# Six jobs instead of four in Strassen form, and the down product four chunks behind instead of eleven

## The edit

Jobs 10 to 15 are done in Strassen form (12 steps) instead of jobs 12 to 15 (8 steps). Down stays 11 chunks behind up to chunk 10; from chunk 11 to 17 two down chunks follow each chunk, and from then on down is 4 chunks behind. Mixing of a group starts one job earlier, its operations are put at other chunks, and its two final additions are done in the first chunks of the next job. The bias is added in place. The layer norm of one half of the first pair of jobs has buffers of its own. The sums of weights on GpSimd are divided in two parts, and the preparation of the next pair of jobs on ScalarE is spread over three steps. Stores come at the end of the queue.

```diff
-    MIX_JOB = [3, 4, 5, 6, 7, 8, 9, 10]
+    MIX_JOB = [2, 3, 4, 5, 6, 7, 8, 9]
...
-    NJC = 12
+    NJC = 10
     KC = NJC * NC
-    NP = 8
+    NP = 12
+    NS = NP // 4
+    LAG_LATE = 4
+    def downs_at(K):
+        if K < LAG:
+            return []
+        return [2 * (K - LAG), 2 * (K - LAG) + 1] if K < 2 * LAG - LAG_LATE else [K - LAG_LATE]
+    DOWN_NEXT = KC - LAG_LATE
+    D_SLOTS = [(1, 1, 1, 1), (0, 0, 0, 1), (0, 1, 0, 1), (0, 1, 0, 1), (0, 1, 1, 1), (0, 1, 1, 2), (1, 1, 1, 1),
+               (0, 1, 1, 1), (1, 1, 1, 2), (0, 1, 1, 1), (1, 1, 0, 1), (0, 1, 0, 1)]
+    EVICT_IN = {1: NJC - 1, 5: NJC, 7: NJC + 1, 9: NJC + 2}
...
 @block.tensor, direct chunks
-                if K >= LAG:
-                    down(K - LAG)
+                for K_down in downs_at(K):
+                    down(K_down)
...
 @block.scalar, Strassen steps (placed by step of four and by place in the step)
+                if (q, place) == (0, "copies_up"):
+                    sc.wait_ge(xl_ready, XU * i)
+                    sc.wait_ge(s_ready, 4 * i)
+                    normalise(MIX, B_LN[i], GROUPS[i][1], first)
+                if (q, place) == (1, "copies_gate"):
+                    normalise(MIX, B_LN[i], GROUPS[i][1], second)
+                if (q, place) == (1, "tile"):
+                    normalise(PREP, NJC + i, GROUPS[i][0], first)
+                if (q, place) == (1, "copies_up"):
+                    normalise(PREP, NJC + i, GROUPS[i][0], second)
...
-            sc.wait_ge(x_mix, NGRP)
+            sc.wait_ge(mixu_summed, NGRP)
...
 @block.vector, direct chunks
+                if c == 4 and j >= 2:
+                    evict_down(j - 1)
+                if c == 0 and g is not None and g >= 1:
+                    mix_add_scans(g - 1)
+                if c == 2 and g is not None and g >= 1:
+                    mix_add_x(g - 1)
+                if j == NJC - 1:
+                    for u in {2: (A22, S1), 4: (A11, A12), 5: (S3, S2, S4)}.get(c, ()):
                         x_unit_lo(dve, u)
...
+                if j == NJC - 2 and c == 0:
+                    dve.wait_ge(x_mix, GROUPS[0][1] + 1)
+                    layer_stats(XTRA, GROUPS[0][1])
+                    mean_var(XTRA, 0)
-                if c == 3 and j >= 2:
-                    evict_down(j - 2)
-                if c == (6 if j == 1 else 4) and 1 <= j < NJC - 1 or K == 5:
+                if c == (6 if j == 1 else 5) and 1 <= j < NJC - 1 or K == 5:
                     split_hi(j + 1)
...
 @block.vector, Strassen steps
+                if v == 0:
+                    mix_add_scans(NGRP - 1)
+                if v in EVICT_IN:
+                    evict_down(EVICT_IN[v])
...
+                    mix_add_x(NGRP - 1)
+                i = v // 4 + 1
+                if v % 4 == 0 and i < NS:
+                    dve.wait_ge(x_mix, GROUPS[i][1] + 1)
+                    layer_stats(MIX, GROUPS[i][1])
+                    mean_var(MIX, B_LN[i])
```

More of the change, by code:

```diff
@@ L62, in macaron_kernel @@
     HT = TT // 2
-    PREP, MIX = 0, 1
-    MIX_JOB = [3, 4, 5, 6, 7, 8, 9, 10]
+    PREP, MIX, XTRA = 0, 1, 2
+    MIX_JOB = [2, 3, 4, 5, 6, 7, 8, 9]
     MIX_OF = {j: g for g, j in enumerate(MIX_JOB)}
@@ L132, in macaron_kernel @@
         wn = sb("wn", [P, 2, NC, D])
-        mixp, mixu, mixv, mixx = (wn[:, a, TT * b:TT * b + TT, :] for a in range(2) for b in range(2))
+        mixp, mixu, mixv, xn_x = (wn[:, a, TT * b:TT * b + TT, :] for a in range(2) for b in range(2))
         bias = sb("bias", [P, D])
[L135 to L140, removed]
+        stats = sb("stats", [P, 3, TT, 6])
+        mv = sb("mv", [P, 3, TT, 2])
+        ve = sb("ve", [P, 3, TT])
+        nmean = sb("nmean", [P, 3, TT])
+        rstd = sb("rstd", [P, 3, TT])
+        nmr = sb("nmr", [P, 3, TT])
         mhalf = sb("mhalf", [P, TT])
@@ L155, in macaron_kernel @@
         coli = sb("coli", [P, P], I32)
-        par = sb("par", [P, P], I32)
-        part = sb("part", [P, P], I32)
+        par = xs0[:, 0, 0, 0:2 * P].bitcast(I32)
+        part = xs0[:, 0, 1, 0:2 * P].bitcast(I32)
         had = sb("had", [P, P])
@@ L197, in macaron_kernel @@
         Tf = wn8[:, 4:8].rearrange("p t (q f) -> p t q f", q=4)
-        S_OF = {S1: wn8[:, 0], S2: wn8[:, 1], S3: wn8[:, 2], S4: wn8[:, 3]}
+        wb6 = wb[:, :, :, :, :].rearrange("p a b c d -> p (a b c d)").rearrange("p (u s) -> p u s", u=6)
+        S_OF = [{S1: a[:, 0], S2: a[:, 1], S3: a[:, 2], S4: a[:, 3]} for a in (wb6, wn8, wn8)]
+        xn_of = [xn[:, PREP], xn[:, MIX], xn_x]
         p5c = {GATE: wn8[:, 4], UP: wn8[:, 5]}
@@ L218, in macaron_kernel, with x_source @@
         sils = [sil[:, i] for i in range(NB)] + [silx[:, :]]
[L220 to L224, removed]
+        XS_OF.append(XS_OF[0])
+        GROUPS = [(2 + 2 * i, 3 + 2 * i) for i in range(NS)]
+        B_KIND = [XTRA] + [MIX] * (NS - 1)
+        B_LN = [0] + [NGRP + i for i in range(NS - 1)]
+        def x_source(i, u):
+            if u in S_OF[i]:
+                return S_OF[i][u].rearrange("p (t k) -> p t k", t=TT)
+            k, half_d = {A11: (PREP, 0), A12: (PREP, 1), A22: (B_KIND[i], 1)}[u]
+            return xn_of[k][:, :, P * half_d:P * half_d + P]
         def w_block(kind, v, name, h):
@@ L314, in macaron_kernel @@
         x_mix = sem("x_mix")
-        stats_ready = [sem("stats_ready_prep"), sem("stats_ready_mix")]
-        mv_ready = [sem("mv_ready_prep"), sem("mv_ready_mix")]
+        stats_ready = [sem("stats_ready_prep"), sem("stats_ready_mix"), sem("stats_ready_xtra")]
+        mv_ready = [sem("mv_ready_prep"), sem("mv_ready_mix"), sem("mv_ready_xtra")]
         xhl_ready = sem("xhl_ready")
-        ln_small = [sem("ln_small_prep"), sem("ln_small_mix")]
+        ln_small = [sem("ln_small_prep"), sem("ln_small_mix"), sem("ln_small_xtra")]
         bias_added = sem("bias_added")
@@ L420, in _ @@
                 transpose_unit(XU + u)
-            for j in range(NJC - 1, NJ - 1):
+            store(NJC - 1)
+            store(NJC)
+            sp.wait_ge(step4_done[GATE], 4)
+            sp.wait_ge(step4_done[UP], 4)
+            for u in range(XU):
+                transpose_unit(2 * XU + u)
+            for j in range(NJC + 1, NJ - 1):
                 store(j)
@@ L492, in mix_bias @@
                 pool.wait_ge(x_ffn, g * TT + TT)
-                pool.wait_ge(x_mix, g)
-                pool.tensor_tensor(mixx, xs[:, g, :, :],
+                pool.wait_ge(xn_ready[MIX], g * TT + TT)
+                pool.tensor_tensor(xs[:, g, :, :], xs[:, g, :, :],
                                    bias[:, :].unsqueeze(1).to_broadcast([P, TT, D]), ALU.add).then_inc(bias_added, 1)
@@ L523, in w_combos, with half_rows, x_first_sum, x_other_sums @@
                         .then_inc(wT_lo, 1)
-            def x_combos(i):
-                pool.wait_ge(x_mix, NGRP)
-                pool.wait_ge(xl_ready, XU * i)
-                pool.wait_ge(xn_ready[PREP], (NJC + i + 1) * TT)
[L530 to L536, removed]
+            def half_rows(k, h):
+                return xn_of[k][:, :, P * h:P * h + P]
+            def x_first_sum(i):
+                if i:
+                    pool.wait_ge(x_mix, NGRP)
+                if i == 2:
+                    pool.wait_ge(xl_ready, XU * i)
+                b = B_KIND[i]
+                pool.wait_ge(xn_ready[b], (B_LN[i] + 1) * TT)
+                pool.tensor_tensor(x_source(i, S1), half_rows(b, 0), half_rows(b, 1), ALU.add).then_inc(s_ready, 1)
+            def x_other_sums(i):
+                pool.wait_ge(xn_ready[PREP], (NJC + i + 1) * TT)
+                pool.tensor_tensor(x_source(i, S3), half_rows(PREP, 0), half_rows(B_KIND[i], 0), ALU.subtract)\
                     .then_inc(s_ready, 1)
                 pool.wait_ge(s_ready, 4 * i + 1)
-                pool.tensor_tensor(x_source(S2), x_source(S1), half_rows(PREP, 0), ALU.subtract).then_inc(s_ready, 1)
+                pool.tensor_tensor(x_source(i, S2), x_source(i, S1), half_rows(PREP, 0), ALU.subtract)\
+                    .then_inc(s_ready, 1)
                 pool.wait_ge(s_ready, 4 * i + 3)
-                pool.tensor_tensor(x_source(S4), half_rows(PREP, 1), x_source(S2), ALU.subtract).then_inc(s_ready, 1)
+                pool.tensor_tensor(x_source(i, S4), half_rows(PREP, 1), x_source(i, S2), ALU.subtract)\
+                    .then_inc(s_ready, 1)
             for j in range(NJC):
                 g = MIX_OF.get(j)
+                if j == NJC - 2:
+                    ln_scalars(XTRA, 0)
                 if 1 <= j:
@@ L548, in _ @@
                     w_combos(0, UP)
+                    w_combos_lo(0, UP)
+                    w_combos(1, GATE)
                 if j == 2:
-                    w_combos(1, GATE)
+                    w_combos_lo(1, GATE)
+                if j == NJC - 1:
+                    x_other_sums(0)
                 if g is not None:
                     ln_scalars(MIX, g)
```

(102 more changed lines are left out.)

15 lines of the change are left out of this document (6 added, 9 removed).

## What the kernel has to compute

```python
x = x + 0.5 * ffn(layernorm(x))                 # x is 16 x 256 x 256, f32
x = x + (layernorm(x) @ (Wr + Wc) + bias)       # Wr, Wc: decays along a row, done as scans
x = x + 0.5 * ffn(layernorm(x))

def ffn(x):                                     # hidden 256, inner 1024
    x = fwht(x * SU_ug) / 64
    up   = x @ W_up.T   * (Wscale_ug[:1024] * 64)
    gate = x @ W_gate.T * (Wscale_ug[1024:] * 64)
    x = fwht(silu(gate) * up * SU_dp) / 64
    return x @ W_down.T * (Wscale_dp * 64)
```

## Baseline

| | us |
|---|---|
| median of 3 runs | 531.63 (531.60 to 531.65) |
| profiled execution, own time | 531.64 |
| its span in the trace | 529.9 |
| TensorE matmul busy | 517.8 (98%) |
| VectorE busy | 396.6 (75%) |
| ScalarE busy | 261.6 (49%) |
| GpSimd busy | 183.0 (35%) |

### One profiled run, no edit

One profiled execution on the slowest core, in us unless ns is written; L12 is line 12 of the kernel. 1 busy time (PEld: TensorE's weight loads), 2 busy tenths in 40 slices (PEclk: granted clock), 3 DMA queues, 4 the chain that ended last, 5 costly groups with the idle time before them and its releaser, 6 DMA issues.

```text
span 529.9 us, 8357 instructions
## 1 busy us (share of the span) xinstructions
PE 517.8 (98%) x3166; PEld 313.3 (59%) x3166; DVE 396.6 (75%) x700; ACT 261.6 (49%) x460; POOL 183.0 (35%) x191
## 2 busy tenths in 40 slices
PE   8999998999999999999999999999989899999997
PEld 7444465556566565655656656566555455566686
DVE  8987685746988979698896969879665668565552
ACT  3896653546244353525436353452753965544510
POOL 1877396535243141524314143342501550000000
PEclk9999999999999999999999999999999999999999
DMA  7802010201102010110201101030261054000012
GB/s 264 333 1 41 0 26 17 40 1 22 20 1 40 2 37 4 21 22 1 41 1 21 19 6 36 1 79 1 63 117 41 1 84 97 0 8 35 0 41 81
DMA packets 45041, 22.06 MB, mean 42 GB/s; under 512 B 38828, under 2 KB 41672, under 8 KB 45000
## 3 DMA queue, kind: packets, MB, share of 16 engines
q1 hardware_dynamic: 45000, 21.52, 15.8%
HBM read 7.88 MB, written 4.19 MB: 23 GB/s over the span
## 4 chain that ended last, share of the span: by engine, by line
PE 80%; DVE 9%; ACT 4%; issue 3%; POOL 2%; DMA 1%; SPq 0%; DVEq 0%; ACTq 0%; POOLq 0%
PE Dn L692 24%; PE G L675 13%; PE U L675 13%; PE T L675 11%; PE U L716 5%; PE G L716 5%; PE T L716 4%; DVE a L1226 2%; ACT xn L819 1%; DVE xhl L1123 1%; PE Dn L709 1%; PE T L692 1%; PE G L692 1%; ACT sil L1004 1%; DVE wn L1284 1%
## 5 line engine op out<-in xcount | busy, mean ns | idle before, releaser
L692 PE MATMUL Dn<-wdn,act 128*128 128x256 f16 x1272 | 156.2, 273 | 1.1 <-DVE wdn L1100 0.6
L952 ACT ACTIVATE act<-a 128x512 f16<-128x512 f32 x116 | 73.2, 631 | 163.0 <-DVE a L1226 152.2
L692 PEld LDWEIGHTS Dn<-wdn,act 128*128 128x128 f16 x1272 | 124.2, 98 | 38.7 <-issue 1.4
L675 PE MATMUL G<-xT,wug 128*128 128x512 f16 x402 | 98.1, 379 | 2.8 <-DMA xT<-xhl 1.8
L1231 DVE SCALAR_TENSOR_TENSOR act<-act,a 128x512 f16<-128x512 f16 x116 | 100.5, 867 | 0.1
L675 PE MATMUL U<-xT,wug 128*128 128x512 f16 x402 | 97.7, 379 | 0.0
L1226 DVE SCALAR_TENSOR_TENSOR a<-U,beta,sil 128x512 f32<-128x512 f32 x67 | 49.9, 745 | 48.8 <-ACT sil L1004 27.7
L675 PE MATMUL T<-xT,wug 128*128 128x512 f16 x348 | 79.8, 379 | 0.0
L675 PEld LDWEIGHTS U<-xT,wug 128*128 128x128 f16 x402 | 39.3, 98 | 47.2
L675 PEld LDWEIGHTS G<-xT,wug 128*128 128x128 f16 x402 | 38.9, 98 | 39.8 <-DMA xT<-xhl 2.8
L1004 ACT ACTIVATE sil<-G,sug 128x512 f32<-128x512 f32 x67 | 45.5, 679 | 21.3 <-PE G L675 21.3
(11 more groups left out here) (208 smaller groups left out, 631.7 us busy)
## 6 DMA issues: line engine op xcount, KB each, us to landing
xs<-in_L_attn_x_dram SPq DMA_DIRECT2D x7, 512.0 KB, 11.5
out_dram<-xs SPq DMA_DIRECT2D x14, 256.0 KB, 2.0
wn<-in_L_ffn_W_up_dram SPq DMA_DIRECT2D x4, 256.0 KB, 5.3
wn<-in_L_ffn_W_gate_dram SPq DMA_DIRECT2D x4, 256.0 KB, 5.5
wds<-in_L_ffn_W_down_dram SPq DMA_DIRECT2D x2, 512.0 KB, 7.3
xs<-in_L_attn_x_dram SPq DMA_DIRECT2D x2, 256.0 KB, 3.0
out_dram<-xs SPq DMA_DIRECT2D x4, 128.0 KB, 1.9
xT<-xhl SPq DMA_TRANSPOSE x23, 3.0
```

The lines of the kernel that those rows point to most:

```text
L675: mm = pe.matmul(banks[bank_of(K)][:, :], wug[:, kind, w, kb, c * P:(c + 1) * P], xT[:, fs, h, :, kb, :], start=(n == 0), stop=(n == 5))
L692: mm = pe.matmul(into[t // 2][:, (t % 2) * D:(t % 2 + 1) * D], acts[SLOT_OF[K]][:, a, t * P:(t + 1) * P], wdn[:, c, w, :], start=(c == 0 a ...
L952: sc.activation(acts[SLOT_OF[K]][:, HI], a32[:, N % NB, :], ACT.Copy, scale=1.0 / LO_UP)\
```

## Measured

Run time went up by 2.4%.

| | before | after |
|---|---|---|
| median | 531.63 us | 544.42 us (543.68 to 544.68) |
| span of the profiled execution | 529.9 us | 542.6 us |
| TensorE busy, matmuls started | 517.8, 3166 | 516.6, 3142 |
| VectorE busy | 396.6 | 413.6 |
| GpSimd busy | 183.0 | 208.7 |

The ratio is 1.0239 (95% interval 1.0224 to 1.0254): 12.8 us slower, where 525.9 us was predicted.

A forecast was written before the change was run, and what follows sets the result against it. TensorE was taken to bound the kernel: 531.6 us, less 5.2 for matmuls removed, less 3 for waits removed, plus 2.5 for waits added, gave 525.9 us, in 523.3 to 529.3.

The forecast's parts named there:

- 24 matmuls fewer, -5.2 us: Up and gate: four more Strassen steps of 42 matmuls instead of 48 save 24, at 0.216 us per 512 columns, 5.2 us.
- The 1.8 us wait for job 2's transpose: TensorE before job 2: about 2.6 us more of its work after the split of the rows should remove this wait.
- The 1.3 us wait for the first units: TensorE at the start of the Strassen part: the wait for the last transposed units was kept, 1.3 us.
- The 1.4 us wait for ScalarE's copy of an up bank: ScalarE's layer norm for the next pair of jobs comes in halves, so this wait should go, or most of it.
- Waits added, 2.5 us: 1.5 us of stall in job 9 from VectorE's waits for ScalarE, plus 1 us in Strassen steps 0 and 1.
- VectorE's load in job 9: 27.4 us a job, less 2.9 for the split it lacks, plus 6.2 for subtractions, is 30.7 us of 31.
- the seven subtractions of the first units: VectorE in job 9, beside a whole mixing: 3 x 1.17 + 4 x 0.69 = 6.2 us.
- The way to the other side: VectorE becomes the limit from job 8 into step 3; a backlog of some 9 us, not hidden by three banks, gives 532.5 us.
- the 0.06 for slower by over 0.2%: Chance given to a slower kernel, beside 0.90 for faster by over 0.2% and 0.04 for within 0.2%.

## Review

### Why the prediction was wrong

The main cause: in each mixing job GpSimd's operations hold operations of VectorE, and the changed kernel has neither their old harmless place for the bias nor the room to absorb the rest. VectorE falls behind, TensorE waits for its evictions and for the first Strassen copies, and its clock is lower behind two of these waits. With GpSimd's two weightings and bias cut to a quarter of their width (the rest of these sums left out), and nothing of VectorE's or ScalarE's work changed, the changed kernel took 527.3 us instead of 544.4; the same cut moved the kernel before from 531.7 to 531.1 us only. VectorE waited for no result of GpSimd between 100 and 360 us, so it is the hold that the cut takes away, and not a late result.

Point by point:

- 24 matmuls fewer, -5.2 us: right. TensorE started 3142 matmuls after 3166, and the cut kernel, 3.8 us faster than the kernel before with the same cut, fits: its waits from 60 us on are 6.5 us against 5.6, so 5.2 - 0.9 = 4.3 us were to be seen.
- The 1.8 us wait for job 2's transpose goes: right. The 1.3 us wait for the first units was to stay: it went too, also in the kernel with GpSimd cut, where no longer wait stands in its place. The 1.4 us wait for ScalarE's copy of an up bank was to go: it did not, such waits became 2.5 us.
- Waits added, 2.5 us: this is the step that failed. VectorE's load in job 9, the last direct job, was put at 30.7 us of 31 and rightly called full, but 1.5 us of stall was taken for it, and 1 us for the first Strassen steps; for the other direct jobs nothing was taken. Measured were 10.5 us for evictions, 3.4 us for the first copy, 2.7 and 2.5 us for additions and copies in the Strassen steps, and 3.3 us of lost clock. The load was also added up from durations of the kernel before, where a low-part operation took 0.89 us on average between 100 and 360 us. These durations hold GpSimd's interference as that kernel laid it out. With the bias put back to back with the first weighting (GpSimd busy without a pause from 237.3 to 242.9 us) one such operation a job took 2.83 us instead of 0.68, and the average rose to 1.15 us: some 2 us a job on an engine that by the count had 3.6 us to spare in a plain mixing job and 0.3 in job 9. The whole diff showed this move of the bias. One term erred to the other side: the seven subtractions of the first units were put at 6.2 us from durations that GpSimd had lengthened, and took 4.7 us.
- The way to the other side was named: VectorE the limit from job 8 on, with a backlog of 9 us and 532.5 us (532.4 by its own terms). That is within 0.2% of the kernel before, so the 0.06 for slower by over 0.2% stood for something worse that was not named. Its direction was right; its start and its price were not. TensorE waited 0.7 us for an eviction as early as 120 to 140 us, VectorE was busy for 19.96 of 20 us from 240 us on (the border of jobs 6 and 7), and with four Strassen jobs instead of six, where the last mixing and the first units lie in different jobs, the kernel still took 540.7 us.

The place where TensorE waits was not the cause. With the extra layer norm of job 8 put behind the eviction, job 8's wait fell from 3.7 to 0.3 us and job 9's rose to 6.2 (543.2 us). With four down chunks held back from job 9 its wait was gone, but the Strassen part began no sooner: ScalarE's first copy came at 356.80 us instead of 356.76 (545.5 us). The part of the loss that does belong to the short distance of the down product is small: at most about 4 us of waits in Strassen steps 1 to 3, where few down chunks are left to put between the products. They were 5.2 us, stayed at 5.1 us when GpSimd was cut, and fell to 1.0 us when four chunks were held back (which gained nothing, since these chunks' 5.2 us of work then came behind the copy).

Of GpSimd's 17.1 us the bias makes up 6.9 (537.5 us with the bias alone cut). It is the small waits of the plain mixing jobs and part of the long ones; 5.4 us for the evictions of jobs 8 and 9, the 3.4 us for the copy and 1.6 us of lost clock stayed, and these go only with the two weightings cut too. Moving the bias behind the second weighting did not help (546.1 us): it then held VectorE's scans, 4.47 us for two instead of 2.33.

The Trainium skill has this under SBUF — State Buffer, section "Who interferes with whom": a VectorE instruction with two inputs in SBUF contends with a GpSimd instruction that reads SBUF, one with at most one does not (outside VectorE's two-port modes), and the one that issues later is blocked until the other has finished. The traces agree on each side: the low-part operation, the split's subtraction and the scans, all with two SBUF tensors, were held (0.68 to 2.83 us, 1.23 to 1.89, 2.33 to 4.47 for two), while one operation of the eviction, which reads PSUM and one SBUF tensor, took 0.48 us with the bias beside it and 0.47 without. The low-part operation that met the bias ended 0.55 us after it, about its own length.

What stays open: 1.0 us of the 12.8 is in none of the terms. Whether the old place of the bias, with its old buffer, would save the whole 6.9 us was not tried, since that buffer now holds a layer norm of job 8. And why the weightings, which held the same operations before, now cost up to 10.2 us is shown only in part: it takes a VectorE with too little room, but how much of that is the later, denser places of its own steps in jobs 8 and 9, and how much the backlog from the bias, was not run by itself.

### What to carry to other kernels

A duration read from a trace holds the interference of the layout that it was read in; when a change moves an operation of GpSimd, look at what VectorE runs beside it before and after, and keep it beside work that reads PSUM or one SBUF tensor only. An operation that costs nothing beside an idle gap can hold a nearly full engine each time it runs: here the bias held VectorE for some 2 us a job, and 6.9 us of that over eight jobs became time of the kernel. When a wait is removed, check whether the engine that was waited for comes any sooner: if its times don't move, the wait will only change its place.

### What the runs showed of the hardware

- The hold goes both ways. GpSimd's power operation on 128x4 elements took 1.02 us in the median, but 2.59 us at 290.3 us in the changed kernel, beside VectorE's low-part operation and the addition of the mixing behind it. The bias itself, 2.36 us in the kernel before, took 3.33 us where VectorE's split had begun first.
- A small shift changes who is held. With another buffer for the first copies, job 8's bias began before the split's subtraction: bias 2.35, subtraction 2.50 and low-part operation 0.68 us. In the changed kernel the subtraction began first: 3.33, 1.89 and 2.83 us, 1.5 us more on VectorE.
- TensorE's clock fell to its lower level, 1.2 instead of 2.4 GHz, twice (granted 0.91 and 0.93 on average over the 20 us around), behind waits of 4.5 and 3.4 us; a wait of 3.7 us at 297 us brought none. In three of the experiments the same wait of 3.7 us in job 8 did bring it (0.91 from 300 to 320 us). Of 12 matmuls of 256 columns, 1.47 us at full clock, those behind the 4.5 us wait took 2.72 in all.
